# A gated recurrence over 64 steps: outputs kept in the place of x and stored from step 45 on, single score groups, prologue products reordered

## The diff under test

The output of a step (h plus x) is written over the part of `xn` that held the untransposed x, instead of into a buffer of two pairs. Its transposes no longer stand in steps 3, 5, 7 and so on, but from step 45 on in 16 batches of two pairs, each in one PSUM bank (0 and 1 in turn), copied by ScalarE in one instruction of up to 512 elements, and stored by the same 32 transfers. The last pair's two halves are transposed and copied separately, on ScalarE and VectorE, and the last step's output is put together from `x - keep` and `zc`. Scores are made for one group at a time, at new steps; turns, attends and the gate pieces are dealt out anew, with a third set of tables from step 44 on. In the prologue the projection weight is loaded by another queue behind the first slice of x, its first products stand between the transposes of that slice, and two matmuls of zeros stand where they were. One of the turns moves from step 0 to step 1, as do the roundings of x for the second group.

```diff
+        def y_of(pair):
+            return xn[:, pair // PAIRS, pair % PAIRS].rearrange("p (k b t) -> p k b t", k=KC, t=2)
...
-        SCORE_AT = {1: [(1, 0), (1, 1)], 2: [(1, 2)], 4: [(1, 3), (1, 4)], 6: [(1, 5), (1, 6)], 8: [(1, 7)]}
-        ATTEND_AT = dict(zip((2, 3, 5, 6, 7, 9, 10, 11), [(1, g) for g in range(G)]))
-        for s in (2, 3):
-            at = 16 * s - 18
-            for step, gs in ((0, (0, 1)), (2, (2,)), (4, (3,)), (6, (4, 5)), (8, (6,)), (10, (7,))):
-                SCORE_AT[at + step] = [(s, g) for g in gs]
-            ATTEND_AT.update(zip([at + step for step in (1, 3, 5, 7, 8, 9, 11, 13)], [(s, g) for g in range(G)]))
-
-        TURN_AT = {4: (2, 0), 8: (2, 1), 12: (2, 2), 13: (2, 3), 18: (3, 0), 26: (3, 1), 28: (3, 3)}
-        TURN_LATE = {26: (3, 2)}
+        SCORE_AT = dict(zip((2, 3, 4, 5, 6, 7, 8, 9), [[(1, g)] for g in range(G)]))
+        ATTEND_AT = dict(zip((3, 4, 6, 7, 8, 9, 10, 11), [(1, g) for g in range(G)]))
+        SCORE_AT.update(zip((14, 15, 16, 18, 19, 20, 22, 23), [[(2, g)] for g in range(G)]))
+        ATTEND_AT.update(zip((15, 16, 18, 19, 20, 22, 23, 24), [(2, g) for g in range(G)]))
+        SCORE_AT.update(zip(range(28, 43, 2), [[(3, g)] for g in range(G)]))
+        ATTEND_AT.update(zip((30, 31, 34, 35, 38, 39, 42, 43), [(3, g) for g in range(G)]))
+
+        TURN_AT = {1: (1, 3), 5: (2, 0), 13: (2, 1), 14: (2, 3), 17: (3, 0), 21: (3, 1), 25: (3, 2), 26: (3, 3)}
+        TURN_LATE = {13: (2, 2)}
+
+
+        OUTPUT_LATE = (45, 46, 49, 50, 53, 54, 57, 58, 60, 61, 62)
+        OUTPUT_AT = (47, 51, 55, 59, 63)
+        OUTPUT_STEPS = sorted(OUTPUT_LATE + OUTPUT_AT)
...
+            weights(W_proj, wp, wp_in)
...
-                sp.wait_ge(o_ready, pair + 1)
+                sp.wait_ge(o_ready, pair // 2 + (pair == T // 2 - 1) + 1)
+                if pair == T // 2 - 1:
+                    sp.wait_ge(o_dve, 1)
...
-            pe.wait_ge(wp_in, 16)
-            for j in range(2):
-                for jj in range(2):
-                    mm(ps[:, 2, B + j:B + j + 1], wp[:, jj, j * P:(j + 1) * P], bias[:, NV + jj:NV + jj + 1],
-                           start=(jj == 0), stop=(jj == 1))
+            warm(2, 7)
...
-            turn_early(0)
+            pe.wait_ge(x_in[0], 16)
+            turn(0, 0, 0)
+            turn(0, 1, 1)
+            pe.wait_ge(wp_in, 16)
+            for j in range(2):
+                for jj in range(2):
+                    i = mm(ps[:, 3, j:j + 1], wp[:, jj, j * P:(j + 1) * P], bias[:, NV + jj:NV + jj + 1],
+                           start=(jj == 0), stop=(jj == 1))
+            i.then_inc(x_off_made, 1)
+            pe.wait_ge(xT_act, 1)
+            turn(0, 2, 0)
+            pe.wait_ge(xT_dve, 1)
+            turn(0, 3, 1)
...
-                if t >= 4:
-                    pe.wait_ge(o_ready, t // 2 - 1)
...
-            def outputs(pair):
-                pe.wait_ge(y_ready, 2 * pair + 2)
-                pe.wait_ge(o_ready, pair)
-                pe.wait_ge(w1_ready, G + scores_by(2 * pair + 3))
-                for k in range(2):
-                    i = nc.tensor.transpose(ps[:, OUT_BANK, k * P:(k + 1) * P],
-                                            y[:, pair % 2, k].rearrange("p b t -> p (b t)"), ident)
+            def output_bank_free(n):
+                if n < 2:
+                    pe.wait_ge(w1_ready, G * SLICES)
+                    pe.wait_ge(x1_ready, x1_before(T))
+                else:
+                    pe.wait_ge(o_ready, n - 1)
+
+            def outputs(n):
+                output_bank_free(n)
+                pairs = range(2 * n, min(2 * n + 2, T // 2 - 1))
+                pe.wait_ge(y_ready, 2 * pairs[-1] + 2)
+                for pair in pairs:
+                    for k in range(KC):
+                        at = pair % 2 * D + k * P
+                        i = nc.tensor.transpose(ps[:, n % 2, at:at + P],
+                                                y_of(pair)[:, k].rearrange("p b t -> p (b t)"), ident)
                 i.then_inc(yT_ready, 1)
 
 
 
-            BEFORE = [((R, 0, 2),), ((C, 0, 2),), ((C, 2, 5),), ((C, 5, 7),)]
-            BEHIND = [((R, 2, 8),), ((R, 8, 12), (Z, 0, 2), (C, 7, 8)), ((Z, 2, 7), (C, 8, 10)), ((Z, 7, 12), (C, 10, 12))]
+            BEFORE = [((R, 0, 3),), ((C, 0, 2),), (), ((C, 7, 9),)]
+            BEHIND = [((R, 3, 9),), ((R, 9, 12), (Z, 0, 3), (C, 2, 4)), ((Z, 3, 6), (C, 4, 7)), ((Z, 6, 12), (C, 9, 12))]
+            BEFORE_OUT = [((R, 0, 3),), ((C, 0, 5),), ((C, 5, 10),), ((C, 10, 12),)]
+            BEHIND_OUT = [((R, 3, 10),), ((R, 10, 12), (Z, 0, 2)), ((Z, 2, 6),), ((Z, 6, 12),)]
             BEFORE_1 = [(), (), ((C, 0, 2),), ((C, 2, 5),)]
-            BEHIND_1 = [(), ((R, 0, 8),), ((R, 8, 12), (Z, 0, 4)), ((Z, 4, 12), (C, 5, 12))]
+            BEHIND_1 = [(), ((R, 0, 8), (Z, 0, 2)), ((R, 8, 12), (Z, 2, 6)), ((Z, 6, 12), (C, 5, 12))]
...
+                if grp == 0:
+                    before, behind = BEFORE_1[v], BEHIND_1[v]
+                elif t < OUTPUT_STEPS[0] - 1:
+                    before, behind = BEFORE[v], BEHIND[v]
+                else:
+                    before, behind = BEFORE_OUT[v], BEHIND_OUT[v]
...
-                    pieces(*(BEFORE if grp else BEFORE_1)[v])
-                    if not more:
-                        warm(2, IN_BANK)
+                    pieces(*before)
+                    if t in OUTPUT_AT:
+                        outputs(OUTPUT_STEPS.index(t))
+                    elif not more:
+                        output_bank_free(OUTPUT_STEPS.index(t))
+                        warm(2, OUTPUT_STEPS.index(t) % 2)
...
-                    pe.wait_ge(xT_dve, 3)
-                    turn(1, 3, 1)
...
-                if v % 2 and t >= 3:
-                    outputs((t - 3) // 2)
-                if not more:
-                    warm(3, IN_BANK)
+                if t in OUTPUT_LATE:
+                    if not more:
+                        warm(2, OUTPUT_STEPS.index(t) % 2)
+                    outputs(OUTPUT_STEPS.index(t))
                 if v == (0 if grp else 1) and more:
                     pe.wait_ge(x_hi_ready, KC * (grp + 2))
+                    if grp:
+                        pe.wait_ge(x_lo_ready, KC * (grp + 1) + 1)
                 if grp == 0 and v == 2:
                     pe.wait_ge(x_lo_ready, KC * 2)
-                for g, a, b in (BEHIND if grp else BEHIND_1)[v] if more else ():
+                for g, a, b in behind if more else ():
                     if g == C:
                         for k in range(KC):
                             pe.wait_ge(c_ready[k], t + 1)
                     i = pieces((g, a, b))
-                    if v == GS - 1 and g == C:
+                    if v == GS - 1 and (g, a, b) == behind[-1]:
                         i.then_inc(x_used, 1)
-            outputs(T // 2 - 1)
+
+            for k in range(KC):
+                pe.wait_ge(o_ready, T // 4 - 1 + k)
+                pe.wait_ge(y_ready, T + k)
+                nc.tensor.transpose(ps[:, k, 0:P], y_of(T // 2 - 1)[:, k].rearrange("p b t -> p (b t)"), ident
+                                    ).then_inc(yT_ready, 1)
...
+            def outputs_back(n):
+                act.wait_ge(yT_ready, n + 1)
+                pairs = min(2, T // 2 - 1 - 2 * n)
+                nc.scalar.copy(turned_back[:, 2 * n:2 * n + pairs, :].rearrange("p n d -> p (n d)"),
+                               ps[:, n % 2, 0:pairs * D]).then_inc(o_ready, 1)
...
-                if v == 1 and t > 1:
+                if v == 1:
                     sigmoids(t - 1)
+                if t == LAST:
+                    outputs_back(T // 4 - 1)
                 if v == GS - 1 and grp + 2 < GROUPS:
                     act.wait_ge(r_ready[KC - 1], t)
                     seed(R, grp + 2)
-                if t in TURN_AT:
+                if t == 1:
+                    for k in range(KC):
+                        round_x1(1, k)
+                elif t in TURN_AT and v == 2:
                     turned_back_in(*TURN_AT[t], IN_BANK)
                 for m in range(KC):
                     act.wait_ge(c_pre[m], t + 1)
@@ -659,22 +705,20 @@
 
                 if t == 0:
                     turned_back_in(1, 2, 0)
-                    turned_back_in(1, 3, 1)
-                    for k in range(KC):
-                        round_x1(1, k)
-                if t == 1:
-                    sigmoids(t)
+                if t in TURN_AT and v == 1:
+                    turned_back_in(*TURN_AT[t], IN_BANK)
                 if t and v == 0 and more:
                     act.wait_ge(z_ready, t + 1)
                     seed(Z, grp + 1)
                     seed(C, grp + 1)
-                if v == 2:
+                if v:
                     sigmoids(t)
                 if t in TURN_LATE:
                     turned_back_in(*TURN_LATE[t], IN_BANK)
-                if v % 2 and t >= 3:
-                    copy_pair((t - 3) // 2)
-            copy_pair(T // 2 - 1)
```

(77 more changed lines are left out.)

## The computation

```python
x, cond = inputs            # x: (64 batch, 64 steps, 256), cond: (64, 256)
...
# layer 0: attention with two keys and values, one learnt (no_op) and one made from cond
q  = x @ W_q + b_q                                  # 16 heads of 16
kv = cond @ W_kv + b_kv
w  = softmax(q . [no_op_k, k1]);  attn = w . [no_op_v, v1]
x  = x + attn @ W_proj + b_proj
# layer 1: a gated recurrence over the 64 steps
xz, xr, xh = x @ W_z, x @ W_r, x @ W
vz, vr, vh = cond @ C_z + b_z, cond @ C_r + b_r, cond @ C + b
for t in range(64):
    z  = sigmoid(xz[t] + h @ U_z + vz)
    r  = sigmoid(xr[t] + h @ U_r + vr)
    hh = tanh(xh[t] + (r * h) @ U + vh)
    h  = (1 - z) * h + z * hh
    out[t] = h
return x + out
```

## Where the time went without the edit

| what | value |
|---|---|
| time, median of 3 runs | 243.69 us (240.03 to 244.48) |
| the profiled execution's own time | 241.78 us |
| its span | 240.0 us |
| TensorE matmul busy | 231.1 us (96%) |
| VectorE busy | 191.9 us (80%) |
| ScalarE busy | 126.8 us (53%) |
| first gate activation of step 1 starts | 39.05 us |
| last step: tanh starts, last `zc` starts, last copy starts | 235.27, 235.53, 237.14 us |

### Its profile

One profiled execution on the slowest core, in us unless ns is written; L12 is line 12 of the kernel. 1 busy time (PEld: TensorE's weight loads), 2 busy tenths in 40 slices (PEclk: granted clock), 3 DMA queues, 4 the chain that ended last, 5 costly groups with the idle time before them and its releaser, 6 DMA issues.

```text
span 240.0 us, 8543 instructions
## 1 busy us (share of the span) xinstructions
PE 231.1 (96%) x3378; PEld 206.8 (86%) x3378; DVE 191.9 (80%) x1014; ACT 126.8 (53%) x487; POOL 0.2 (0%) x4
## 2 busy tenths in 40 slices
PE   8899999999999999999999999999999999999994
PEld 4768998999999999999998999999988888879652
DVE  2464796878989889898979798989897878787773
ACT  2034965564746566664666564646463636363332
POOL 0000000000000000000000000000000000000000
PEclk9799999999999999999999999999999999999999
DMA  6997000000000000000000000000000000000001
GB/s 208 372 390 322 1 4 1 3 25 22 26 25 25 25 22 27 25 25 0 26 25 25 25 26 23 25 25 26 22 25 25 25 23 26 25 25 23 25 25 44
DMA packets 9047, 12.49 MB, mean 52 GB/s; under 512 B 816, under 2 KB 8496, under 8 KB 8496
## 3 DMA queue, kind: packets, MB, share of 16 engines
q1 hardware_dynamic: 8192, 11.16, 13.0%
q10 hardware_dynamic: 816, 0.79, 1.0%
HBM read 7.75 MB, written 4.19 MB: 50 GB/s over the span
## 4 chain that ended last, share of the span: by engine, by line
PE 90%; ACT 2%; DMA 2%; DVE 2%; issue 1%; ACTq 0%; DVEq 0%
PE ps L255 69%; PE ps L437 5%; PE ps L456 3%; PE ps L295 3%; DMA wp<-in_L_cond_W_proj 2%; PE ps L283 2%; PE ps L313 2%; PE ps L365 2%; PE ps L340 1%; ACT r_g L639 1%; PE ps L259 1%; DVE rh L801 1%; ACT xT L559 1%; PE ps L276 1%; PE ps L418 1%
## 5 line engine op out<-in xcount | busy, mean ns | idle before, releaser
L255 PE MATMUL ps<-h,u 128*128 128x64 f16 x1512 | 61.9, 194 | 0.3
L255 PEld LDWEIGHTS ps<-h,u 128*128 128x128 f16 x1512 | 52.0, 98 | 7.7 <-DVE h L801 2.8
L255 PE MATMUL ps<-x_hi,w_hi 128*128 128x256 f32 x192 | 56.0, 312 | 1.8 <-ACT r_g L639 0.9
L255 PE MATMUL ps<-x_hi,w_lo 128*128 128x256 f32 x192 | 51.1, 292 | 0.0
L639 ACT ACTIVATE r_g<-ps 128x64 f32<-128x64 f32 x126 | 21.3, 221 | 49.3 <-PE ps L255 49.3
L657 ACT ACTIVATE c_g<-ps 128x64 f32<-128x64 f32 x128 | 21.7, 221 | 36.1 <-PE ps L255 35.9
L255 PE MATMUL ps<-rh,u 128*128 128x64 f16 x756 | 39.3, 195 | 0.9 <-DVE rh L801 0.3
L801 DVE TENSOR_TENSOR rh<-r_g,hs 128x64 f16<-128x64 f32 x126 | 27.9, 221 | 15.3 <-ACT r_g L639 13.0
L255 PEld LDWEIGHTS ps<-x_hi,w_hi 128*128 128x128 f32 x192 | 36.3, 189 | 3.0 <-issue 2.8
L255 PEld LDWEIGHTS ps<-rh,u 128*128 128x128 f16 x756 | 29.1, 98 | 8.3 <-DVE rh L801 4.2
L255 PEld LDWEIGHTS ps<-x_hi,w_lo 128*128 128x128 f32 x192 | 35.5, 190 | 0.0
(11 more groups left out here) (76 smaller groups left out, 275.0 us busy)
## 6 DMA issues: line engine op xcount, KB each, us to landing
xn<-in_x SPq DMA_DIRECT2D x4, 1024.0 KB, 9.7
out<-turned_back SPq DMA_DIRECT2D x32, 128.0 KB, 2.1
wkv<-in_L_cond_W_kv ACTq DMA_DIRECT2D x2, 256.0 KB, 3.4
wqT<-in_W_qT SPq DMA_DIRECT2D x1, 256.0 KB, 5.6
wp<-in_L_cond_W_proj ACTq DMA_DIRECT2D x1, 256.0 KB, 5.7
w_rec<-in_L_cond_U_z SPq DMA_DIRECT2D x1, 256.0 KB, 7.3
w_rec<-in_L_cond_U_r SPq DMA_DIRECT2D x1, 256.0 KB, 7.4
w_rec<-in_L_cond_U SPq DMA_DIRECT2D x1, 256.0 KB, 8.0
```

Of the source, the lines that this page charges most:

```text
L255: return mm(dst, lhsT, rhs, start=False, stop=False, skip_group_check=True)
```

## A guess before measuring

The prediction took the 3.04 us chain of gates as the step's floor, capping loop gains at 6.4 us. Terms 2.5 + 0.8 + 0.8 + 0.5 = 4.6, say 4.8 us, from 243.7 gave 238.9 us, range 235.5 to 242.5.

## On the chip

New time over old: 1.0088, so slower.

The changed kernel takes 243.20 us (median of 20 runs, 242.66 to 245.19) against 243.53 us (median of 20, 240.03 to 246.72); the ratio of the two is 1.0088, 95% interval 1.0055 to 1.0121. The ratio leaves out executions over 1.5% above the fastest of their own kernel, and as the kernel before has a few near 240 us, this takes out its upper ones and puts the ratio above that of the medians. Either way nothing was gained: 4.8 us had been forecast.

A forecast was written before the change was run, and what follows sets the result against it.

The forecast's parts named there:

- the outputs' transposes as a gain in the loop: Steps up to 44 lose 21 output pairs, 4.4 us of TensorE work at 0.2 us a pair; counted as 2.5 us gained.
- more mask matmuls: In the loop, seven more mask matmuls on TensorE take back an estimated 0.8 us of the relief.
- this floor: In a loop step with little else on TensorE, the chain of gates takes 3.04 us.
- a ceiling over the whole loop: Removing TensorE work can give back at most 6.4 us in the loop, most of it before step 16.
- a discount of about 1 us: Part of the loop's relief falls in steps already at 3.04 us, so only 2.5 us was counted; no separate size given.
- The way to slower that the forecast named: Group-start wait for x's remainder and longer fillers take back 7 us, ending at 246 us; slower by over 2%: 0.06.
- The prologue: Before the steps, query products start about 1.2 us earlier, moved products cost some 0.4 us later: 0.8 us gained.
- Step 1 and the tail: Step 1 loses a turned copy and two roundings, 0.8 us; the last step a VectorE operation and half a copy, 0.5 us.

## Afterwards

### Why the prediction was wrong

The main cause: the change gained about 5.6 us ahead of step 1 and in the tail, and lost 5.2 us from step 1 to 63. With the prologue alone put into the kernel before, the median fell by 4.05 us; step 0 to 1 became 1.09 us shorter and the tail 0.45 us. The stretch from step 1 to step 63 grew from 194.91 to 200.08 us, 3.2 us of it because scores, attends and turns of two slices were put into other steps: with these put back (three turns of the third slice only to a neighbouring or a later step) and nothing else changed, the kernel took 239.75 us instead of 243.20 us. Of the rest, 1.04 us lies from step 44 to 63 and 0.76 us from step 1 to 12, where a wait for a sigmoid in step 9 accounts for 0.6 us and the remainder was not taken apart. -4.05 - 1.09 - 0.45 + 5.17 is -0.4 us; the medians differ by -0.33 us. That gain and loss nearly cancel is chance. With the places put back the time came within 1 us of the forecast 238.9 us, but by the prologue, and not by the loop, from which the forecast had over half of its gain.

*The step that failed: the outputs' transposes as a gain in the loop.* The forecast valued 21 pairs of transposes at 4.4 us of TensorE time, took 0.8 us off for more mask matmuls and some for steps already at the length of the chain, and counted 2.5 us. With the outputs alone moved, steps 1 to 44 took 137.10 us; with them in place, 137.14 us. Most odd steps of the kernel before, which held the transposes, already took 3.04 us, the length of the chain of gates: step 17 goes from 91.86 to 94.90 with a pair in it at 92.82. These rows of the kernel before show it, the last with the busy us of TensorE and of its weight loads from 92 to 104 us:

```profile
91.86 0.28 ACT L642 ACTIVATE z_g<-ps 128x128 f32<-128x128 f32 x1
...
92.82 0.41 PE L456 MATMUL ps<-cst,y 128*128 128x128 f32 x2
...
94.90 0.28 ACT L642 ACTIVATE z_g<-ps 128x128 f32<-128x128 f32 x1
...
92.00:104.00 12.00, 11.99 (x200) 11.47 (x199) 10.50 (x62) 7.19 (x28) 0.00 (x0) 1.00 0.07 24
```

The prediction knew this floor, and used it for a ceiling over the whole loop and for a discount of about 1 us that it did not work out; it had to be asked step by step whether the step that is relieved is above the floor, and nearly all of the term would have gone. Busy shares could not tell: from 92 to 104 us TensorE showed 11.99 of 12 us busy, and with the transposes gone the same steps showed 11.98. The Trainium skill (Perfetto Trace Analysis, Identifying the Most-Contended Engine) warns that the busy share of matmuls does not tell well how close TensorE is to roofline, and the trace agrees: work went and the share stayed. It recommends the share of peak arithmetic and the share of weight loads instead. The first was not worked out here; the second was 11.47 of 12 us, with 11.29 us after the removal and steps no shorter, so in this loop neither busy share showed the slack.

*What the forecast left out: the cost of the new places.* It priced only additional mask matmuls, and not the steps into which the new tables put the scores, attends and turns. In these traces a step takes extra TensorE work for nothing up to the gaps of its chain; what holds up the chain beyond them lengthens it. Before, scores and attends of a slice mostly alternated; after, the steps that held both (15, 16, 19, 20, 23) took 3.39 to 3.45 us instead of, for the most part, 3.04 us, step 13, with two turns that need the same bank, 4.38 us, and steps 17, 21 and 25, in which a turn stands 0.30 to 0.35 us for the bank of the attend of the step before, 3.45 to 3.47 us. Steps 18 and 22, with score and attend but no gate pieces ahead of the C products, stayed at 3.04 us. The old places brought the stretch from 12 to 44 from 103.50 to 100.27 us, with 100.13 us in the kernel before. Scores and attends of the third slice stood in 13 steps before and in 9 after, seven of which held both.

*The way to slower that the forecast named*, a new wait at the start of each group and longer fillers ahead of the candidate gate (C), came true in part. The overrun of that gap is what lengthened the steps with a score and an attend, by these on top of the gate pieces; with the longer pieces kept and the old places for scores, attends and turns, the stretch from 12 to 44 was within 0.14 us of the kernel before. The last four groups that have the wait became 0.25 us longer each, 1.04 us from step 44 to 63, with TensorE idle for 0.33 us at the new wait. But the wait was not the cause by itself: with it moved behind five pieces that do not need it, 58.81 us became 58.68 us, as the five pieces ahead of the candidate gate's products in the next step then held that up.

*The prologue was right in direction and mis-sized: 0.8 us forecast, 4.05 us measured.* The forecast counted TensorE's wait for the projection weight and the moved products, and not what the wait did to the work behind it. In the profile before, TensorE was idle for 0.91 us, and from 8 to 10 us its granted clock was 0.53, near the lower of its two levels (1.2 of 2.4 GHz); the query products took 5.17 us (the clock is the third number from the end of the last row):

```profile
7.44 1.26 PE L276 MATMUL ps<-small,wp 128*128 128x1 f32 x8 [0.91 <-DMA wp<-in_L_cond_W_proj]
8.56 5.17 PE L283 MATMUL ps<-blk,wqT 128*128 128x256 f32 x16
...
8.00:10.00 2.00, 2.00 (x9) 1.73 (x9) 0.91 (x2) 0.00 (x0) 0.00 (x0) 0.53 0.99 357
```

In another trace with the same prologue the weight came later, the wait was 2.34 us, the clock 0.50, and the same products took 5.96 us. In two traces of the changed kernel, without a wait, the clock stayed at 1.00 and they took 3.69 and 4.48 us. The Trainium skill (TensorE: Matmul & The Clock Gate, Part 1, What's actually happening) says that the array's clock is throttled by default and that activity releases it; the traces agree so far that the clock fell behind the wait and, in the profile before, was back at 1.00 from 12 us on, with TensorE at work. How the 4.05 us divide between the wait, the clock and the new order is not shown, and the granted clock is not the whole of it. Of 26 executions of the kernel before that stood beside the experiments, those with a mean granted clock of 0.986 took 243.45 to 245.50 us and those at 0.998 or 0.999 took 239.69 to 240.48 us, about the 239.74 us of the new prologue; but four at 1.00 took 243.57 to 243.80 us, and no trace shows why. The profile of before was moreover a lucky execution, 1.75 us under its median, so that its rows showed the prologue's cost too small.

*Step 1 and the tail were sized well*: 0.8 us forecast and 1.09 us measured for the turned copy and the roundings that left the chain; 0.5 us forecast and 0.45 us measured for the last step.

### What to carry to other kernels

Work that stands in the gaps of a dependency chain was free here until a gap was full, so a gain or a loss from moving it is read step by step, against the length of a step that has nothing else in it; a busy engine does not say that the engine sets the time. When work is dealt out anew, price the steps that receive it, and look for two pieces that need the same bank in one step or in neighbouring ones. A short wait early in a program can cost more than itself: here 1.6 us more of it, with the clock at its lower level for longer, became 3.05 us. The prologue is also where executions of this kernel differed, so compare traces stretch by stretch before their spans are compared.

### What the runs showed of the hardware that was not expected

Between traces of the same steps nearly all of the scatter sat in the prologue. From step 1 to 63 the two traces of the changed kernel took 200.08 and 200.27 us, while step 0 came at 35.41 and 33.11 us; with the old prologue it came at 35.64 and 38.69 us. With the old prologue the late weight goes with the size: it landed 5.7 us after its issue in one trace and 7.3 us in the other, and that difference of 1.6 us became 3.05 us by step 0, while the query products ran at the lower clock for longer. With the new one no wait and no fall of the granted clock is there to go by: at 1.00 in both traces, the same two matmuls of zeros took 1.06 us in one and 0.59 us in the other, the key and value products ahead of them 3.51 and 2.28 us. So a granted clock of 1.00 in these rows does not say how fast TensorE runs this early in the program; why the two executions differ stays open.
